# A two-layer token model on one core: the second layer's attention, output projection, routing and shared expert merged into one stage, dispatched rows in one region per expert, and expert weights that stream in as the stationary operand

### What does this kernel compute?

```python
def _L1_attn_ref(...):
    ...
    scores = jnp.einsum('bhqd,bhkd->bhqk', q, k) * scale
    scores = jnp.where(causal[None, None], -jnp.inf, scores)
    attn = jax.nn.softmax(scores, axis=-1)
    out = jnp.einsum('bhqk,bhkd->bhqd', attn, v)
    return out.transpose(0, 2, 1, 3).reshape(b, s, E) @ wo + bo

def _L1_ffn_ref(...):
    shared = jnp.einsum('td,dh->th', x_flat, shared_w1.T)
    shared = jnp.einsum('th,hd->td', jax.nn.silu(shared), shared_w2.T)
    gate_logits = x_flat @ gate_w.T
    top_k_gates, top_k_idx = jax.lax.top_k(gate_logits, TOP_K)
    top_k_gates = jax.nn.softmax(top_k_gates, axis=1)
    ...
    h = jnp.einsum('td,ehd->teh', x_flat, experts_w1)
    expert_out = jnp.einsum('teh,edh->ted', jax.nn.silu(h), experts_w2)
    selected = jnp.einsum('ted,te->td', expert_out, gates)
    return (shared + selected).reshape(B, S, D)

h = h + _L1_attn_ref(_layernorm(h, axis=-1), ...)
h = h + _L1_ffn_ref(_layernorm(h, axis=-1), ...)
```

### What was edited?

Attention, output projection, routing and shared expert of the second layer become one pipelined stage, by the same function that the first layer uses (`attention_beside`, not changed by the diff). Its pipeline has four depths: scores of batch n, exponentials and values of n - 1, and in 16 slices, one beside each head, the rest of the chain of n - 2 and n - 3. The shared expert's Silu is computed as half of x (1 + tanh(x / 2)), and the factor of one half is applied when the result is added. Each expert owns a region of the dispatch buffer, so a batch's rows are sent in the same stage as soon as they are routed; blank rows are sent behind each expert's last row instead of a prefill of the whole buffer, and a tile reads its rows at an address from a register. The layer norm's rows are sent with all 8 gates. In the experts, the first weights (1 MB per expert) are loaded anew for each tile into one of two buffers and are the stationary operand of 128 moving columns, so the hidden units come out on the partitions and nothing is turned again. The numbers of tiles (49), of indirect transfers of rows (6 per batch) and of row additions (49) stay.

```diff
-IDS, WTS, TID = D, D + 8, D + 15
-ROW = D + 16
 TID0 = D + E0
 ROW0 = TID0 + 1
 FAR = float(4 * E0 * CAP)
@@ -50,14 +47,17 @@
 DEEP = 4
-E1, HID = 8, 1024
-SLOT_TILES = (2 * T + E1 * (128 - 1)) // 128
+E1, HID, K1 = 8, 1024, 2
+SLOT_TILES = (K1 * T + E1 * (128 - 1)) // 128
+TID1 = D + E1
+ROW1 = TID1 + 1
+CAP1 = 128 * -(-(T + 128) // 128)
+FAR1 = float(4 * E1 * CAP1)
...
+class OutputRouteShare1:
+    SLICES = 16
+    VECTOR_STEPS = 22
+    POOL_STEPS = 1
+    TURN_ATT, OUT, SUM, INVERT, NORM, TURN_X, LOGITS, CHOOSE, GATES, PLACE, DOWN, SHARE = 0, 1, 2, 3, 4, 5, 6, 7, 8, 10, 11, 14
+    UP = {6: (0,), 7: (1, 2), 8: (3, 4), 9: (5, 6), 10: (7,)}
+    MC = HID // 128
...
+        self.p = ps("_r1_p", [128, 2, 512])
+        self.p_three = self.p[0:TP, :, :].rearrange("p b n -> p (b n)")[:, D:4 * D].rearrange("p (j d) -> p j d", j=NT)
+        self.p_lg = self.p[0:TP, 1, 0:NT * E1].rearrange("p (j e) -> p j e", j=NT)
+        self.p_pos = self.p[0:TP, 0, 0:NT * E1].rearrange("p (j e) -> p j e", j=NT)
+        self.p_total = self.p[:, 0, 0:E1]
...
+    def sync(self, sp, m):
+        t = self.t
+        sp.wait_ge(self.z_added, m + 1)
+        for p0, p1 in ((0, 96), (96, TP)):
+            sp.dma_start(t.out[ds(S * m, S), :].rearrange("(j p) d -> p j d", p=TP)[p0:p1, :, :],
+                         t.h[p0:p1, ds(NT * m, NT), :]).then_inc(t.sem.based, 16)
...
+    def scatter(self, pool, m, first, count):
+        t = self.t
+        pool.wait_ge(self.slots_ready, m + 1)
+        pool.wait_ge(self.rows_kept, m + 1)
+        settle(pool, t)
+        for one in range(first, first + count):
+            j, k = one // K1, one % K1
+            self.nc.gpsimd.indirect_dma_start(t.disp1, bass.IndirectOffsetOnAxis(ap=self.slots[:, j, k:k + 1], axis=0),
+                                              self.row_now[:, j, :], None, bounds_check=E1 * CAP1 - 1,
+                                              oob_is_err=True).then_inc(self.sent, 16)
...
+    def pool_end(self, pool):
+        t = self.t
+        pool.wait_ge(self.ends_ready, 1)
+        settle(pool, t)
+        for e in range(E1):
+            self.nc.gpsimd.indirect_dma_start(t.disp1, bass.IndirectOffsetOnAxis(ap=self.ends[:, e:e + 1], axis=0),
+                                              t.blank[:, :], None, bounds_check=E1 * CAP1 - 1,
+                                              oob_is_err=True).then_inc(self.sent, 16)
+        pool.wait_ge(self.sent, 16 * (NT * K1 * B + E1))
...
+    def up(self, pe, m, c):
+        if c == 1:
+            pe.wait_ge(self.lg_read, m + 1)
+        if c > 1:
+            pe.wait_ge(self.g_ready, self.MC * m + c - 1)
+        for i in range(2):
+            mm = self.nc.tensor.matmul(self.p[:, c % 2, 0:S], self.sw1[:, i, 128 * c:128 * c + 128], self.xT[:, i, :],
+                                       start=(i == 0), stop=(i == 1))
+        mm.then_inc(self.h_made, 1)
+    def tensor(self, pe, m, k):
+        nc, t, MC = self.nc, self.t, self.MC
...
+        if k in (self.OUT, self.SUM):
+            if k == self.OUT:
+                pe.wait_ge(self.aT_ready, m + 1)
+            for j in (0,) if k == self.OUT else (1, 2):
+                nc.tensor.matmul(self.p_three[:, j, :], self.one_row[:, :], t.bo[0:1, :], start=True, stop=False)
+                for c in range(2):
+                    mm = nc.tensor.matmul(self.p_three[:, j, :], self.xT[:, c, TP * j:TP * j + TP], t.wo[:, c, :], start=False, stop=(c == 1))
+            if k == self.SUM:
+                mm.then_inc(self.y_made, 1)
...
+        for c in self.UP.get(k, ()):
+            self.up(pe, m, c)
+        if k == self.PLACE:
+            pe.wait_ge(self.taken_ready, m + 1)
...
+        if self.DOWN <= k <= self.SHARE:
+            if k == self.DOWN:
+                pe.wait_ge(self.g_ready, MC * (m + 1))
+            for one in range(6 * (k - self.DOWN), 6 * (k - self.DOWN) + 6):
+                j, c = (1, 2, 0)[one // MC], one % MC
+                if j == 0 and c == 0:
+                    pe.wait_ge(self.pos_read, m + 1)
+                    if isinstance(m, int) and m == B - 1:
+                        pe.wait_ge(self.total_read, 1)
+                mm = nc.tensor.matmul(self.p_three[:, j, :], self.g[:, c, TP * j:TP * j + TP], self.sw2[:, c, :], start=(c == 0), stop=(c == MC - 1))
+            if k == self.SHARE:
+                mm.then_inc(self.z_made, 1)
...
+        for c in self.UP.get(k, ()):
+            act.wait_ge(self.h_made, MC * m + c + 1)
+            act.wait_ge(self.z_made, m)
+            nc.scalar.activation(self.g[:, c, :], self.p[:, c % 2, 0:S], ACT.Tanh, scale=0.5).then_inc(self.tanh_ready, 1)
...
+        for c in self.UP.get(k, ()):
+            done = MC * m + c + 1
+            dve.wait_ge(self.tanh_ready, done)
+            g = self.g[:, c, :]
+            nc.vector.scalar_tensor_tensor(out=g, in0=g, scalar=1.0, in1=self.p[:, c % 2, 0:S], op0=ALU.add, op1=ALU.mult).then_inc(self.g_ready, 1)
...
+        step(nc.vector.scalar_tensor_tensor(out=self.past[:, :], in0=t.tile_expert[:, :], scalar=float(CAP1), in1=self.past[:, :],
+                                            op0=ALU.mult, op1=ALU.add))
+        step(nc.vector.tensor_scalar(self.past[:, :], self.past[:, :], float(E1 * CAP1), None, ALU.min))
+        step(nc.vector.tensor_copy(t.tile_row_u[:, :], self.past[:, :]))
...
-                sp.dma_start(t.disp1[ds(128 * RUN * n, 128 * RUN), :].rearrange("(m p) r -> p m r", p=128), blank_rows).then_inc(t.sem.prefilled, 16)
...
+    w1 = [sb(f"w1{u}", [128, 2, HID]) for u in range(2)]
+    w2s = sb("w2s", [128, E1, MC, D])
...
+            def load(i, u):
+                row = nc.sync.value_load(t.tile_row_u[0:1, ds(i, 1)], min_val=0, max_val=E1 * CAP1)
+                e = nc.sync.value_load(t.tile_expert_u[0:1, ds(i, 1)], min_val=0, max_val=E1 - 1)
+                sp.wait_ge(x_free, i + 1)
+                sp.dma_start(x[u][:, :], t.disp1[ds(row, 128), :]).then_inc(x_loaded[u], 16)
+                if not isinstance(i, int) or i > 1:
+                    sp.wait_ge(h_made, 2 * i - 2)
+                sp.dma_start(w1[u][:, :, :], io["ew1"][ds(e, 1)].rearrange("a p c n -> p (a c) n")).then_inc(w1_loaded[u], 16)
+            load(0, 0)
             for e in range(E1):
...
+                sp.dma_start(w2s[:, e, :, :], io["ew2"][e]).then_inc(w2_loaded, 16)
+                if e == 0:
+                    load(1, 1)
+            load(2, 0)
+            with sp.Fori(1, last // 2) as r:
+                load(2 * r + 1, 1)
+                load(2 * r + 2, 0)
...
+            def up(i, r, u):
+                pe.wait_ge(w1_loaded[u], 16 * (r + 1))
                 pe.wait_ge(x_ready, i + 1)
                 for m in range(2):
-                    pe.wait_ge(s_ready, 2 * i - 1 + m if not isinstance(i, int) or i else 0)
-                    for c in range(2):
-                        mm = nc.tensor.matmul(p_h[m][:, :], xT[u][:, c, :], t.w1s[:, ds(e, 1), c, HALF * m:HALF * m + HALF].rearrange("p a n -> p (a n)"),
-                                              start=(c == 0), stop=(c == 1))
+                    if not isinstance(i, int) or i:
+                        pe.wait_ge(g_ready, 2 * i - 1 + m)
+                    for k in range(HALF):
+                        h0 = 128 * (HALF * m + k)
+                        for c in range(2):
+                            mm = nc.tensor.matmul(p_h[m][:, k, :], w1[u][:, c, h0:h0 + 128],
+                                                  xT[u][:, c, :], start=(c == 0), stop=(c == 1))
                     mm.then_inc(h_made, 1)
-                return e
-            def turn_hidden(i):
-                for m in range(2):
-                    pe.wait_ge(s_ready, 2 * i + m + 1)
-                    pe.wait_ge(g_ready, 2 * i - 1 + m if not isinstance(i, int) or i else 0)
-                    for k in range(4):
-                        mm = nc.tensor.transpose(p_s[m][:, k, :], silu[:, HALF * m + 128 * k:HALF * m + 128 * k + 128], t.ident[:, :])
-                    mm.then_inc(s_turned, 1)
...
-                    mm = nc.tensor.matmul(p_y[u][:, 0:D], g[:, m, :], w2s[:, ds(e, 1), m, :].rearrange("p a n -> p (a n)"),
+                    mm = nc.tensor.matmul(p_y[u][:, 0:D], g[u][:, m, :], w2s[:, ds(e, 1), m, :].rearrange("p a n -> p (a n)"),
...
+            with pe.Fori(0, last // 2 - 1) as r:
+                up(2 * r + 1, r, 1)
                 turn(2 * r + 2, r + 1, 0)
                 down(2 * r, 0)
-                turn_hidden(2 * r + 1)
-                up(2 * r + 2, 0)
+                up(2 * r + 2, r + 1, 0)
                 turn(2 * r + 3, r + 1, 1)
                 down(2 * r + 1, 1)
-                turn_hidden(2 * r + 2)
-            last = SLOT_TILES - 1
-            up(last - 1, 1)
...
+            def hidden(i, u):
+                if not isinstance(i, int) or i > 1:
+                    act.wait_ge(y_made, i - 1)
                 for m in range(2):
                     act.wait_ge(h_made, 2 * i + m + 1)
```

(139 more changed lines are left out.)

866 lines of the change are left out of this document (241 added, 625 removed).

### What does the profiler show before the change?

The page is one execution under the profiler, slowest core; times in us unless marked ns, Lnnn a source line. Parts: engine busy times, 40 slices in busy tenths (PEclk is TensorE's granted clock), DMA queues, the critical chain, the costliest instruction groups (busy, mean ns, idle before and its releaser), DMA issues. The chain is left out here.

```text
span 2299.7 us, 38008 instructions
## 1 busy us (share of the span) xinstructions
PE 1772.0 (77%) x9811; PEld 1200.9 (52%) x9812; DVE 935.9 (41%) x2784; ACT 607.5 (26%) x1440; POOL 591.1 (26%) x526
## 2 busy tenths in 40 slices
PE   8908569999998349994756789968849219999998
PEld 6704235545554248882425566646637106776665
DVE  5605456777763213333645565522340002222222
ACT  1102225444444012221322344513222001111111
POOL 2302300444445544451120000010004421112211
PEclk9855558899988679996876887988959659999999
DMA  4333544443320059995769588013013251121221
GB/s 109 137 109 81 117 49 56 64 45 45 45 27 15 8 143 264 268 248 123 177 141 79 54 69 73 3 42 154 13 29 84 66 199 29 33 35 33 33 35 26
DMA packets 212288, 193.43 MB, mean 84 GB/s; under 512 B 56327, under 2 KB 191977, under 8 KB 208900
## 3 DMA queue, kind: packets, MB, share of 16 engines
q1 hardware_dynamic: 162164, 170.02, 34.5%
q0 software_dynamic: 50064, 22.67, 7.4%
HBM read 119.69 MB, written 89.31 MB: 91 GB/s over the span
## 5 line engine op out<-in xcount | busy, mean ns | idle before, releaser
L1529 POOL DMA_INDIRECT disp<-a_r_row_now,a_r_slots x144 | 195.6, 1359 | 228.3 <-ACT a_r_row_now L1648 149.1
L1344 ACT ACTIVATE a_probs<-a_pt 111x333 f32<-111x333 f32 x384 | 158.2, 447 | 211.5 <-PE a_pt L1267 208.6
L1382 DVE TENSOR_REDUCE a_nmax<-a_ps 111x1 f32<-111x333 f32 x384 | 168.3, 497 | 93.0 <-PE a_ps L1250 88.6
L2523 PE MATMUL e_ph<-w1s,e_xT 128*128 x392 | 180.7, 605 | 0.6 <-ACT e_xT L2577 0.6
L2543 PE MATMUL e_py<-e_w2s,e_g 128*128 x784 | 177.4, 379 | 1.0 <-DVE e_g L2615 1.0
L925 DVE TENSOR_REDUCE a_nmax<-a_ps 111x1 f32<-111x111 f32 (+2 forms) x384 | 128.9, 383 | 99.0 <-PE a_ps L797 96.1
L2650 POOL DMA_INDIRECT out<-e_y,e_who x49 | 75.7, 1546 | 348.9 <-DVE e_y L2621 348.9
L2543 PEld LDWEIGHTS e_py<-e_w2s,e_g 128*128 128x128 f32 x784 | 145.2, 190 | 19.4 <-issue 1.7
L900 ACT ACTIVATE a_probs<-a_pt 111x333 f32<-111x333 f32 (+2 forms) x384 | 108.6, 357 | 171.1 <-PE a_pt L813 171.0
L2584 ACT ACTIVATE e_silu<-e_ph 128x512 f32<-128x512 f32 x98 | 58.5, 597 | 317.7 <-PE e_ph L2523 317.7
L1267 PE MATMUL a_pt<-a_qst,a_kst 99*111 (+1 forms) x384 | 123.5, 375 | 24.0 <-DMA a_qst<-rowmax 15.2
(11 more groups left out here) (312 smaller groups left out, 3267.6 us busy)
## 6 DMA issues: line engine op xcount, KB each, us to landing
e_w<-in_w SPq DMA_DIRECT2D x64, 352.0 KB
e_w<-in_w SPq DMA_DIRECT2D x64, 176.0 KB
disp<-empty SPq DMA_DIRECT2D x8, 1284.0 KB, 8.3
e_x<-disp SPq DMA_DIRECT2D x64, 160.5 KB, 4.3
disp<-blank SPq DMA_DIRECT2D x8, 1088.0 KB, 7.7
w1s<-in_ew SPq DMA_DIRECT2D x8, 1024.0 KB, 15.7
e_w2s<-in_ew SPq DMA_DIRECT2D x8, 1024.0 KB, 12.2
a_qst<-split SPq DMA_DIRECT2D x96, 83.2 KB
```

Of the source, the lines that this page charges most:

```text
L1344: nc.scalar.activation(probs[h % (2 * NGROUP)][:, i, q0:S], p_t[:, (NT * h + i) % n_banks, q0:S], ACT.Exp).then_inc(exp_made, 1)
L1382: nc.vector.tensor_reduce(nmax[:, j, h:h + 1], p_s[:, j, 0:w], AX_X, ALU.max, negate=True).then_inc(s_max, 1)
L1529: self.nc.gpsimd.indirect_dma_start(t.disp0, bass.IndirectOffsetOnAxis(ap=self.slots[:, j, k:k + 1], axis=0), self.row_now[:, j, :], None, ...
L2523: mm = nc.tensor.matmul(p_h[m][:, :], xT[u][:, c, :], t.w1s[:, ds(e, 1), c, HALF * m:HALF * m + HALF].rearrange("p a n -> p (a n)"), start ...
```

### How fast was the old version?

| what | value |
|---|---|
| median of 3 runs | 2310.19 us (2303.28 to 2315.84) |
| profiled execution | 2301.58 us, span 2299.7 us |
| TensorE matmul busy | 1772.0 us, 77% |
| VectorE, ScalarE, GpSimd busy | 935.9, 607.5, 591.1 us |
| granted TensorE clock, mean of the span | 0.825 |
| moved by the DMA engines | 193.43 MB |
| highest rate in one of 40 slices | 268 GB/s |

### What did the forecast say?

The prediction took TensorE, with holes, to bound most of the stretch before the last experts, and to be full in them. Its terms, 83 + 46 - 8 + 5 = 126 us off 2310, gave 2184, taken as 2180 us; range 2115 to 2245.

### Faster or slower?

Run time went down by 4.0%.

The kernel after takes 2215.06 us (median of 4 runs, 2212.96 to 2216.83) beside 2308.3 us of the kernel before: a ratio of 0.9602 (95% interval 0.9571 to 0.9634), 93 us less. The span of its profiled execution is 2211.1 us, against 2299.7.

What follows compares the result with a forecast made beforehand.

Steps and rivals of the forecast that it cites:

- the main cause: Second layer's stages before the experts: once merged, scatters, selection arithmetic and layer-norm waits lie beside attention; 83 us less.
- the merged term: Merged stage: 448 us of TensorE work at full clock, 515 at 0.87, plus 30 ramp and tail: 545, 83 us less.
- The prefill: Rotary stage: the prefill of the dispatch buffer leaves it, 5 us less.
- The opening of the experts: Start of the last experts: the opening loads cost 8 us more.
- the eight transposes: Last experts: the transposes of the hidden rows go, 0.95 us per tile, 46 us less, with stationary loads hidden.
- The strongest way to a slower end: Merged stage at 0.74 of the clock, tiles waiting for megabytes every 10 us: about 2415 us; chance of slower 0.05.

### Why was the prediction right within its range and wrong in its parts?

The forecast was 2180 us with a range of 2115 to 2245; the kernel takes 2215.06. It promised 126 us less than before, and 93 came. The direction and the main cause held, one term of the sum failed, and another came out close by luck.

**The main cause.** The change takes 93 us off because attention, projection, routing and shared expert became one stage in which TensorE is seldom without work. In the stages that were merged, TensorE had 215 us without work in 683; it now has 93 in 597. Half of the idle time that went, 60 of 122 us, is one wait: at the end of the row scatters TensorE stood still for 81.5 us, and now for 21.1. The new experts alone, behind the old stages, gave a ratio of 0.9934, about 14 us; both parts give 0.9602; so the merge is worth about 77 us. Two runs say how. When only the order of the old shared expert was changed, so that seven batches of it instead of four ran beside the row scatters, the time fell by 36 us: TensorE's wait behind the scatters shrank from 81.5 to 19.0 us, and its waits for the layer norm grew from 41.5 to 70.6. When 21 of 24 second matmuls of the shared expert were left out of the merged stage, the span fell by 61 us and the batch period from 64.9 to 57.8 us, in a single run: mostly TensorE's work sets the pace of the merged stage, and the scatters, the selection and the layer norms beside it are mostly hidden. No run took the scatters, the selection or the layer norms out one by one, so the shares of the 77 us beyond the wait at the scatters are read from the traces.

**The size of the merged term: 83 us forecast, 77 by the runs, 84 in the trace.** It is close by luck, for two pairs of errors cancel. The first pair is in the batch. Its work was put at 56 us at full clock and the granted clock at 0.87, which makes 64 us. In the four middle batches the clock was 0.95 and a batch took 64.9 us, of which TensorE was busy for 61; at full clock that is an estimated 58 us. So the work and the remaining idle time were put too low, and the clock in these batches as well. The second pair is in the ends. The old stages were taken to begin near 1245 us, but the rotary projections ended at 1188.6 us (the last two passes start at 1187.4) and attention's first matmul was at 1219.5; the old stretch was 683 us long and not 628. Ramp and tail of the merged stage were put at 30 us; what its 597 us hold beyond eight periods of 64.9 us is 78 us. Both lengths were about 50 us too short, and the difference did not show it.

**The prefill: 5 us forecast, about 1 found.** The last passes of the rotary projections start at 1187.4 us before and at 1186.1 after. Attention nevertheless starts 13 us earlier (1206.1 instead of 1219.5 us), which the forecast did not have; these 13 us are part of the 84. TensorE's first attention matmul waits for stacked keys from memory in both kernels, 18.8 instead of 30.9 us. The new stage asks for its stacks in transfers of 83 KB and not of 166. No run changed the size of these transfers alone.

**The opening of the experts: 8 us lost forecast, 4 measured.** From the first turn to the first second matmul it takes 32.7 instead of 28.8 us.

**The step that failed: 46 us for the eight transposes.** The forecast left them out of each tile, at 0.95 us for 49 tiles, and took TensorE to stay full. Only 8.6 us came out of the tiles. The reasoning on TensorE was nearly right. The eight transposes held it for 0.87 us of a tile (1909.27 to 1910.14 us before) and not 0.95. In their place 32 passes with stationary weights took 3.73 us, where 8 passes of 512 columns had taken 3.60, so the stationary loads are hidden but for 0.13 us per tile. The Trainium skill, "TensorE: Matmul & The Clock Gate", section "Architectural detail: the array is 16× 32×32, not 1× 128×128", says that TensorE's queue can pull weight loads ahead of matmuls in flight. The trace agrees, with 0.117 us per pass of 128 columns. Without other limits a tile takes 7.19 us instead of 7.93, so the term should have been 0.74 x 49 = 36 us. (These are the times from the first addition to the last, divided by 48; in the middle of the stage a tile without other limits takes 7.25 us.)

What the forecast left out is the addition of the rows. It priced the megabyte of a tile as a rate only (150 GB/s forecast, 165 measured, against a peak of 268 in a slice) and did not ask what else it delays. With two buffers, VectorE's step for the next tile waits for the addition of two tiles back to land. Before, between 1950 and 2250 us, the landing took 3.7 us and VectorE still waited for TensorE afterwards. One row of its DMA issues (times, median us to landing) and one of its waits (us in total, times, longest):

```profile
out<-e_y,e_who POOLq DMA_INDIRECT x38, 3.7
DVE e_y L2621 <- PE e_py L2543: 84.8, 37, 2.6
```

After, the landing takes 5.7 us in the median and up to 6.8, and with the addresses, the weighted rows and the issue of the next addition, 2.3 us more, this chain takes 7.0 to 9.1 us per tile, mostly longer than TensorE's 7.25. With four buffers for the additions, and the weights streamed as before, the kernel took 2186.02 us and a tile 7.25 us. With two buffers, and with weights loaded for the first two tiles only, it took 2194.53 us and a tile the same. So about 27 us of the forecast's 46 are lost to this chain, and 10 were never there.

**The strongest way to a slower end did not come.** It was a merged stage at a granted clock of 0.74 with a tile of 10 us that waits for its megabyte. The clock was 0.86 over the stage. The megabyte lands 5.8 us after its issue, and TensorE waited for it 2.8 us in total between 1850 and 2150 us. It does harm by the neighbour it slows.

### What carries over to other kernels?

Look first at the stretches in which the fullest engine has nothing to do, and at whether work that exists already can be moved there: one changed loop bound gave 36 us where a new stage gave 77. Look also at what the moved work covered before, for that hole can open again: here 62 us were filled and 29 opened. When a change adds traffic, ask not only whether the rate fits, but which transfer with a waiter shares its moment, and how many buffers lie behind that transfer. A chain that had 2.3 us of slack per tile (VectorE's wait for TensorE, 84.8 us in 37 tiles) can become the limit when the main engine gets faster and the landing slower at once; here two more buffers for the weighted rows, of 1 KB per partition each, and for their addresses and gates give back 29 us by the medians, 27 of them in the tiles of the profiled executions.

### What did the runs show of the hardware?

- A row addition of 128 rows of 1 KB landed in 3.7 us with little traffic. It took 5.7 us (4.7 to 6.8) when a load of 1 MB had been issued 0.7 to 0.9 us ahead of it, 3.9 us when the load was 2.0 us ahead, and 3.8 us when it was issued 2.3 us behind it, at a higher mean rate (183 against 165 GB/s). With no such loads it landed in 3.8 us. That the order of issue makes the difference is read from the timelines; no run changed the order alone.
- Stationary loads of 128 x 128 in 32-bit floats stayed nearly hidden behind passes of only 128 columns: 32 passes in 3.73 us, 0.117 us each, against 3.60 us for 8 passes of 512 columns, with the weight loads busy for 189 of 200 us in the kernel with four buffers.
- In the four middle batches of the merged stage the granted clock was 0.95, with TensorE busy for 250 of 266 us; in the old attention stage it was 0.80, with TensorE busy for 240 of 300 us, and while only scatters ran it was 0.51, near the lower level of 1.2 GHz.
